# An embedding and interaction tower on one core: weight loads issued at once, and weight-only work moved to earlier iterations

## The diff under test

The loads of `wlt` no longer wait for unit 0's gathers but for `ld_wr`, the last load of the dense part. They are issued in another order and without waits between the first eleven: `wl` in two pieces of 1 MB, then the nine pieces for `wb` and `mw`; the 15 loads of rows still wait for `wb`'s pieces. Semaphores are split by queue order. `x_sums` moves from iteration 1 to iteration -1; `expand(0)`, `squares(0)`, `var_y(0)` and `scale_y(0)` move from iteration 0 to -1; `zx_weights` moves from iterations 3 and 4 (two parts each) to -1, -1, 0 and 1; `z_weights` moves from iteration 0 to -2, `merge_mask` from 0 to -1, `merged_scales` from 1 to 0, and the copies of `zx_weights` from 4 to 1. No work is added or removed.

```diff
@@ -63,7 +63,6 @@
 NM = PR // 2
 ZC = NM + 2
 NK = NM // 4
-N_MERGED = 4 + NM - 1
 KD = USED // P
 KR = DD // P
 KW = KD + KR
@@ -199,7 +198,8 @@
         ld_wl = [sem(f"ld_wl{h}") for h in range(2)]
         ld_wr = sem("ld_wr")
         dense_done, dense_ready, h1_added = sem("dense_done"), sem("dense_ready"), sem("h1_added")
-        placed, merged = sem("placed"), sem("merged")
+        placed, merged = [sem("placed0"), sem("placed1")], [sem("merged0"), sem("merged1")]
+        rows_placed = sem("rows_placed")
         idx_ready = sem("idx_ready")
         gathered = [sem(f"gathered{u}") for u in range(NU)]
         setup_v = sem("setup_v")
@@ -247,14 +247,14 @@
         V = numbered(
             "wsum1", "wmean1", "wsc", "selsum", "selmean", "selc", "g2", "sel0", "wvf", "wsum", "wsumsum",
             "wmean", "rest0", "part0", "left0", "part1", "left1", "part2", "xst", "xmv", "xinv", "xnmr", "bs9_0", "ws9_0", "bs9_1", "ws9_1",
-            "bs9_2", "ws9_2", "bs9_s1", "ws9_s1", "ws9r", "g31", "sel", "win0", "win1", "win2", "win3", "below",
-            "gibj", "gjbi", "gij", "mxi", "mxj", "mxs", "mxx", "mx", "gab", "gall", "gma", "gboth",
+            "bs9_2", "ws9_2", "bs9_s1", "ws9_s1", "ws9r", "g31", "sel", "gibj", "gjbi", "gij", "mxi", "mxj", "mxs", "mxx",
+            "mx", "win0", "win1", "win2", "win3", "below", "gab", "gall", "gma", "gboth",
             "gnone", "gmb", "mw0", "mw1", "mw2", "mw")
         PES = numbered(
             "wsct", "g", "x", "g31", "xt", "xs", "wx")
         AS = numbered(
-            "table", "wsce", "xstd", "xn", "xt", "xs", "m0", "m1", "m2", "m3",
-            "xrows", "wx0", "wx")
+            "table", "wsce", "xstd", "xn", "xt", "xs", "xrows", "wx0", "wx",
+            "m0", "m1", "m2", "m3")
         @block.sync
         def _(sp):
             sp.dma_start(rel[:, :, :, :], lookups).then_inc(ld_rel, 16)
@@ -266,25 +266,24 @@
             sp.dma_start(w1s[:, KD:KW, :], w1[:, KD:KW, :]).then_inc(ld_wr, 16)
 
 
-            sp.wait_ge(gathered[0], 16 * kof(0)[1])
+            sp.wait_ge(ld_wr, 16)
+            for h in range(2):
+                sp.dma_start(wl[:, 4 * h:4 * h + 4, :], wlt[:, 4 * h:4 * h + 4, :]).then_inc(ld_wl[h], 16)
             for q in range(4):
                 n, lo = (NK, NK) if q < 3 else (NK - 1, NK + 1)
                 at = PR * ((q + 1) % 4)
-                sp.dma_start(wb[PR * q:PR * q + PR, 0:n, :], wlt[at:at + PR, lo:lo + n, :]).then_inc(placed, 16)
-            sp.dma_start(wb[3 * PR:P, NK - 1, :], wlt[3 * PR:P, NG - 1, :]).then_inc(placed, 16)
+                sp.dma_start(wb[PR * q:PR * q + PR, 0:n, :], wlt[at:at + PR, lo:lo + n, :]).then_inc(placed[q % 2], 16)
+            sp.dma_start(wb[3 * PR:P, NK - 1, :], wlt[3 * PR:P, NG - 1, :]).then_inc(placed[0], 16)
             for q in range(4):
                 lo = 0 if q < 3 else 1
                 at = PR * ((q + 1) % 4)
-                sp.dma_start(mw[PR * q:PR * q + PR, 0:NK, :], wlt[at:at + PR, lo:lo + NK, :]).then_inc(merged, 16)
-            sp.wait_ge(placed, 16 * 5)
+                sp.dma_start(mw[PR * q:PR * q + PR, 0:NK, :], wlt[at:at + PR, lo:lo + NK, :]).then_inc(merged[q % 2], 16)
+            sp.wait_ge(placed[0], 16 * 3)
+            sp.wait_ge(placed[1], 16 * 2)
             for r in range(NM - 1):
                 at = PR * ((r + 1) % 4) + NM
                 sp.dma_start(wb[r:P:PR, 0:NK, :], wlt[at:at + NM, (r + 1) // 4, :].rearrange("(g q) d -> q g d", q=4)
-                             ).then_inc(merged, 16)
-            for h in range(2):
-                sp.dma_start(wl[:, NG // 2 * h:NG // 2 * (h + 1), :], wlt[:, NG // 2 * h:NG // 2 * (h + 1), :]
-                             ).then_inc(ld_wl[h], 16)
-                sp.wait_ge(ld_wl[h], 16)
+                             ).then_inc(rows_placed, 16)
             for c in range(KD):
                 if c:
                     sp.wait_ge(ld_w1, 16 * c)
@@ -524,6 +523,7 @@
             def x_sums():
                 pe.wait_ge(setup_a, AS["xt"])
                 pe.wait_ge(cleared, 3)
+                pe.wait_ge(dense_ready, KH)
 
                 pe.matmul(ph[64:65, 0:B], tt[:, 0, PR + 1:YC], tt[:, :, PR], start=True, stop=True).then_inc(setup_pe, 1)
 
@@ -548,13 +548,18 @@
             dense_rows(1)
             for i in range(-2, NU + 1):
                 t, k = i // UPT - 1, i % UPT
-                if 0 <= i < NU:
+                if 0 < i < NU:
                     expand_bias(i)
                     expand(i)
                 if 0 <= i - 1 < NU:
                     gram(i - 1)
                 if 0 <= i + 1 < NU:
                     contract(i + 1)
+                if i == -1:
+                    x_sums()
+                    expand_bias(0)
+                    expand(0)
+                    zx_weights(0)
                 if 0 <= t and k == 1:
                     flat_linear(t, 2)
                 if 0 < t and k == 2:
@@ -562,12 +567,12 @@
                     top2(t - 1, 3)
                 if 0 <= t and k == 3:
                     top1(t, 0)
-                if i in (3, 4):
-                    zx_weights(2 * i - 6)
                 if 0 <= i - 1 < NU:
                     shuffle(i - 1)
                 if 0 <= i + 2 < NU:
                     transposes(i + 2)
+                if -1 <= i <= 1:
+                    zx_weights(i + 2)
                 if 0 <= t and k == 1:
                     flat_linear(t, 3)
                 if 0 <= t and k == 2:
@@ -593,10 +598,6 @@
                 if 0 <= t and k == 3:
                     top1(t, 2)
                     top1(t, 3)
-                if i == 1:
-                    x_sums()
-                if i in (3, 4):
-                    zx_weights(2 * i - 5)
             flat_linear(NT - 1, 2)
             flat_linear(NT - 1, 3)
             flat_linear(NT - 1, 4)
@@ -747,7 +748,9 @@
             def scale_merged(g):
 
                 act.wait_ge(setup_v, V["gma"])
-                act.wait_ge(merged, 16 * N_MERGED)
+                act.wait_ge(merged[0], 16 * 2)
+                act.wait_ge(merged[1], 16 * 2)
+                act.wait_ge(rows_placed, 16 * (NM - 1))
                 act.activation(mw[:, g, :], mw[:, g, :], ACT.Copy, scale=gma[:, g:g + 1]).then_inc(setup_a, 1)
 
             act.dma_start(first[:, :, :, :], starts).then_inc(ld_first, 16)
@@ -757,21 +760,25 @@
             dense_copy(0)
             for i in range(-2, NU + 1):
                 t, k = i // UPT - 1, i % UPT
-                if i == 2:
-                    x_sums_copy()
-                if 0 <= i < NU:
+                if 0 < i < NU:
                     squares(i, 0)
                     squares(i, 1)
                 if 0 <= t and k == 2:
                     std_o(t)
                 if 0 <= i - 1 < NU:
                     zq_base(i - 1)
-                if 0 <= i < NU:
+                if 0 < i < NU:
                     std_y(i)
                 if 0 <= i + 1 < NU:
                     wt_copy(i + 1)
+                if i == -1:
+                    x_sums_copy()
+                    squares(0, 0)
+                    squares(0, 1)
                 if 0 <= i + 2 < NU:
                     embt_copy(i + 2)
+                if i == -1:
+                    std_y(0)
                 if i == -2:
                     dense_copy(1)
                     x_norm()
@@ -787,16 +794,15 @@
                 if i == -2:
                     x_affine()
                     dense_copy(2)
-                if i == -1:
                     dense_copy(3)
+                if i == 1:
+                    scale_x_rows()
+                    zx_weights_copy()
                 if i == 2:
                     scale_merged(0)
                     scale_merged(1)
                     scale_merged(2)
                     scale_merged(3)
-                if i == 4:
-                    scale_x_rows()
-                    zx_weights_copy()
             relu2(NT - 2)
             std_o(NT - 1)
             relu1_last(0)
@@ -1058,25 +1064,32 @@
                 t, k = i // UPT - 1, i % UPT
                 if 0 < t and k == 3:
                     y_copy(t - 1)
-                if 0 <= i < NU:
+                if 0 < i < NU:
                     var_y(i, 0)
                     var_y(i, 1)
+                if i == -1:
+                    var_y(0, 0)
+                    var_y(0, 1)
                 if 0 <= i - 1 < NU:
                     zq_merge(i - 1)
                 if 0 <= t and k == 2:
                     normalise(t)
-                if 0 <= i < NU:
+                if 0 < i < NU:
                     scale_y(i, 0)
                     scale_y(i, 1)
                 if 0 <= i + 2 < NU:
                     products(i + 2)
+                if i == -1:
+                    scale_y(0, 0)
+                    scale_y(0, 1)
+                if 0 <= i + 2 < NU:
                     scale_rows(i + 2)
                 if i == -2:
                     spread_wsi_rest()
+                    z_weights()
```

(5 more changed lines are left out.)

## The program it belongs to

```python
x = layer_norm(dense_t @ Wd.T, gd, bd)                       # 512 x 128
y = layer_norm(einsum('bnd,ed->bne', sparse_t, Ws), gs, bs)  # 512 x 26 x 128
y = layer_norm(einsum('bne,pn->bep', y, Wsi), gsi, bsi)      # 512 x 128 x 32
T = concatenate([x[:, None, :], swapaxes(y, 1, 2)], axis=1)  # 512 x 33 x 128
Z = einsum('bnd,bmd->bnm', T, T)
out = layer_norm(Z[:, TRIL_I, TRIL_J] @ Wl.T, gl, bl) * mask # 512 x 512, 384 in use
h = concatenate([out, r_dense_t], axis=1)
h = maximum(h @ W_top1 + b_top1, 0.0)
h = maximum(h @ W_top2 + b_top2, 0.0)
y = h @ W_top3
```

## Baseline

| | |
|---|---|
| time, median of 3 | 186.11 us (185.73 to 188.66) |
| time of the profiled execution, and its span | 188.76 us, 186.9 us |
| TensorE matmuls busy | 153.5 us (82%) |
| VectorE / ScalarE / GpSimd busy | 114.7 / 68.6 / 105.4 us |
| chain that ended last | TensorE 48%, VectorE 19%, GpSimd 11%, issue 8%, ScalarE 6%, DMA 5% |
| mean granted TensorE clock | 0.936 of full speed |
| gathers | 104, one each 1.25 us as a rule, median 2.5 us from issue to landing |

### Its profile

How to read it: one execution, slowest core, us unless ns; L and a number is a source line. 1 busy time by engine, 2 the same in 40 slices (tenths; PEclk the granted TensorE clock), 3 DMA queues, 4 the chain that set the end, 5 groups by cost and what they waited for, 6 DMA issues and landing times.

```text
span 186.9 us, 5288 instructions
## 1 busy us (share of the span) xinstructions
PE 153.5 (82%) x2211; PEld 103.7 (55%) x2211; DVE 114.7 (61%) x269; ACT 68.6 (37%) x184; POOL 105.4 (56%) x112
## 2 busy tenths in 40 slices
PE   0598906866694989899988989999998999879884
PEld 0474604444533655556566866766776667565573
DVE  0787800748678457936689783687877468860320
ACT  2006511513343372426443361534426235421121
POOL 6878877778777778778777777877840000000000
PEclk9999985578579699999999999999999999999999
DMA  5834993946545111111111111111110000000000
GB/s 166 319 90 113 207 196 80 214 114 181 157 118 162 32 23 32 21 32 28 31 25 30 32 21 32 32 27 27 28 25 4 0 4 4 0 5 4 0 0 0
DMA packets 6101, 12.21 MB, mean 65 GB/s; under 512 B 2349, under 2 KB 2605, under 8 KB 5598
## 3 DMA queue, kind: packets, MB, share of 16 engines
q1 hardware_dynamic: 2606, 8.41, 16.5%
q0 software_dynamic: 3328, 3.41, 9.2%
q10 hardware_dynamic: 144, 0.05, 0.1%
HBM read 11.87 MB, written 0.00 MB: 64 GB/s over the span
## 4 chain that ended last, share of the span: by engine, by line
PE 48%; DVE 19%; POOL 11%; issue 8%; ACT 6%; DMA 5%; ACTq 0%; DVEq 0%; POOLq 0%
POOL emb L312 11%; PE pq L339 8%; PE po L426 8%; DVE vary L835 4%; DMA emb<-table,idx 4%; PE pq L330 4%; PE pw L359 4%; PE pg L413 4%; PE pv L381 4%; PE ph L472 3%; PE ph L460 3%; PE pg L398 3%; PE ph L537 3%; ACT embt L626 3%; DVE prod L815 2%
## 5 line engine op out<-in xcount | busy, mean ns | idle before, releaser
L312 POOL DMA_INDIRECT emb<-table,idx x104 | 102.1, 982 | 32.2 <-issue 31.3
L835 DVE TENSOR_REDUCE vary<-sq 128x16 f32<-128x512 f32 x32 | 20.4, 678 | 11.2 <-ACT sq L643 11.1
L815 DVE TENSOR_TENSOR prod<-pq,emb 128x384 f32<-128x384 f32 (+1 forms) x16 | 9.5, 591 | 26.2 <-PE pq L339 17.0
L359 PE MATMUL pw<-sel,emb 128*128 128x192 f32 (+4 forms) x128 | 22.7, 322 | 1.1 <-DVE emb L827 1.1
L339 PE MATMUL pq<-g,embt 128*128 128x128 f32 x104 | 18.1, 320 | 6.2 <-ACT embt L626 6.2
L643 ACT ACTIVATE sq<-pv 128x512 f32<-128x512 f32 x32 | 17.3, 593 | 13.4 <-PE pv L381 13.3
L359 PEld LDWEIGHTS pw<-sel,emb 128*128 128x128 f32 x128 | 19.9, 198 | 3.9 <-DVE emb L827 2.9
L339 PEld LDWEIGHTS pq<-g,embt 128*128 128x128 f32 x104 | 14.9, 217 | 10.9 <-ACT embt L626 10.7
L845 DVE TENSOR_TENSOR tt<-pv,invy 128x512 f32<-128x512 f32 x32 | 20.6, 686 | 0.6
L398 PEld LDWEIGHTS pg<-tt 128*32 128x32 f32 x1024 | 11.8, 111 | 13.3 <-issue 12.6
L381 PE MATMUL pv<-wt,wvf 64*128 64x512 f32 x64 | 18.8, 668 | 0.0
(11 more groups left out here) (138 smaller groups left out, 204.5 us busy)
## 6 DMA issues: line engine op xcount, KB each, us to landing
wl<-wlt SPq DMA_DIRECT2D x2, 1024.0 KB, 8.2
emb<-table,idx POOLq DMA_INDIRECT x104, 2.5
mw<-wlt SPq DMA_DIRECT2D x4, 256.0 KB
wb<-wlt SPq DMA_DIRECT2D x3, 256.0 KB, 4.2
w1s<-w SPq DMA_DIRECT2D x3, 256.0 KB, 2.7
b_sb<-pack_b SPq DMA_DIRECT2D x1, 648.5 KB, 7.1
dts<-denset SPq DMA_DIRECT2D x1, 512.0 KB, 5.9
w1s<-w SPq DMA_DIRECT2D x1, 512.0 KB, 7.7
```

The lines of the kernel that those rows point to most:

```text
L312: pool.indirect_dma_start(emb[:, k, :], None, table, bass.IndirectOffsetOnAxis(ap=idx[:, k:k + 1], axis=0)).then_inc(gathered[u], 16)
L359: mm = pe.matmul(pw[(t * UPT + mm_) % 2][:, (lo - UR * mm_) * PR:(hi - UR * mm_) * PR], lhs, sel[:, c, lo - b0:hi - b0, :].rearrange("p j ...
L835: dve.tensor_reduce(vary[u % 2][:, s * UR:(s + 1) * UR], sq[:, s, :].rearrange("p (b q) -> p b q", q=PR), AX.X, ALU.add).then_inc(vary_rea ...
```

## On the chip

The kernel now needs 3.8% more time.

The changed kernel took 195.41 us (median of 4 runs, 192.91 to 196.78) beside 186.63 us for the kernel before (185.73 to 188.66). The ratio is 1.0377, with a 95% interval of 1.0293 to 1.0461: 3.8% slower, where 178 us was predicted. The profiled execution took 195.93 us, its span is 194.1 us.

The account below looks back on a forecast made before the run. Bounds: early gather waits on TensorE, then from about 40 us TensorE and the chain through VectorE. Gains of 3.4, 5, 2 and 2 us, taken as 12, were capped at 8: 186.1 - 8 = 178.1 us, range 174 to 184.

Parts of the forecast that it names:

- It moves the weight-only work into those gaps: Early TensorE waits for gathers, 5.39 us before unit 1's transposes and 1.44 us before unit 2's, would take the moved work.
- The four parts cost 6.9 us, I count 5: Iterations 3 and 4: taking away four `zx_weights` parts of 1.72 us each, 6.9 us, was counted as 5 us gained.
- A busier TensorE should keep more of its clock, worth perhaps 2 us: Early stretch with granted clock 0.65: filling TensorE's waits would keep the clock higher, a gain of perhaps 2 us.
- The loads: Units 0 and 1: 4 MB in flight delays their gathers, 2.7 us off the cap; unit 2's come about 2 us earlier.
- The slower outcome that I named: Loads hold unit 0's gathers and GpSimd back over 5 us, clock falls earlier: 185 us; chance of within 2% was 0.17.
- The 3.4 us of VectorE in iteration 0: VectorE's work between unit 2's scaling and the reduction at 46.46 us leaves the chain, a gain of 3.4 us.
- The cap of 8 us on the gain: GpSimd's last gathers limit the gain to 10.7 us, less 2.7 us for gathers delayed by the loads.

## Review

### Why the prediction was wrong

178 us was forecast, between 174 and 184, and 195.41 us was measured beside 186.63 us before, a ratio of 1.0377: 3.8% slower (interval 2.9 to 4.6%). The main cause is one of the moves: the four parts of `zx_weights`, the weight-only product on TensorE, now stand in the first iterations, ahead of or between a unit's transposes and its product with `g`, which VectorE waits for. With those parts alone put back into iterations 3 and 4 the kernel took 188.29 us, a ratio of 1.0083 to the kernel before in place of 1.0377: this move is 2.9 of the 3.8 points. All four parts together are 7.6 us of matmuls.

**"It moves the weight-only work into those gaps": the step that failed.** The gaps were TensorE's waits of 5.39 and 1.44 us for the rows of units 1 and 2. I took a gap in the trace before for a gap in the trace after. With the early loads unit 0's transposes start at 20.96 us and not at 16.00, so TensorE is behind and meets units 1 and 2 with their rows already there; it waits for gathers only at unit 0, for 5.25 us, ahead of all the moved work. What then sets the pace is a loop through TensorE, ScalarE and VectorE. The parts, 1.98, 1.88, 3.01 and 3.62 us long, went into it: VectorE's four waits for the product with `g` in that stretch add up to 13.9 us, against 7.4 us with the parts put back into iterations 3 and 4, and 4.9 us with all four, 6.7 us with three of them, in the early iterations but behind that product. That the gap closed is not the whole of it: with the loads held until unit 0's gathers were in, TensorE still waited 3.21 us for unit 1's rows, behind the first part; those rows came 3.4 us later than in the kernel before, and the changed kernel was 3.1% slower all the same.

**How much of it is the place inside the iteration.** With three of the parts moved behind the product with `g` and nothing else altered, the ratio fell from 1.0377 (1.0293 to 1.0461) to 1.0229 (1.0149 to 1.0309), about half of the move's cost, though the two intervals just touch; unit 4 started at 58.73 us in place of 66.45.

**"The four parts cost 6.9 us, I count 5": the size that was wrong, and its sign.** I read the time that a part has on the chain of waits as what its removal gives. The chain of the kernel before holds only three of the four, at 71.15, 76.24 and 82.11 us, 5.2 us together; the one at 66.66 us is not on it. And between the transposes of units 4 and 7, where all four had been, the changed kernel needs 29.4 us and the kernel with them put back 28.3. With 7 of the 8 matmuls left out of the kernel before altogether it took 189.6 us, 1.2% (0.4 to 2.0%) more than with them. One part had run while TensorE would otherwise wait for VectorE's copy into `zq`, which `merge_weights` (2.74 us) delays; without it TensorE waits 2.76 us there, and four matmuls soon behind take 3.62 us in place of 1.88, at a granted clock of 0.50 in place of 1.00. The one execution of four that kept a mean clock of 0.945 took 187.31 us, as much as the kernel before: the removal gave nothing, and its loss goes with the clock, as far as four executions show. The Trainium skill's page "TensorE: Matmul & The Clock Gate", section "HAM oscillation — how this bites in real kernels", describes a kernel whose matmul bursts fall back to the lower clock after waits between them, there waits for DMAs. The trace agrees in the effect, 3.62 against 1.88 us, here behind a wait for VectorE. The changed kernel too has a lowered clock near there: between 64 and 72 us it is 0.63 to 0.74 in the traces of all four kernels with the four parts early, and 1.00 in those of the three that have them whole in iterations 3 and 4. The place (1.5 points) and this loss (1.2 points) together come near the 2.9 points; that they add up so was not tested, and the fit may be luck.

**"A busier TensorE should keep more of its clock, worth perhaps 2 us": half right.** Early the granted clock rose, 0.89 in place of 0.65 between 24 and 32 us. Between 64 and 72 us it stood at 0.67 in place of 1.00. Busy time of TensorE's matmuls is 154.5 us as against 153.5, though the work is the same.

**The loads: right in direction, small, and not the cause.** I expected unit 0's rows to be late and unit 2's to be 2 us early. The last of unit 0's gathers, issued at 13.69 us, took 7.23 us to arrive, where the median is 2.5. With the loads alone changed unit 0 started 4.6 us late and unit 2 2.2 us early, and the kernel took 186.79 us beside 187.41, a ratio of 0.996. The Trainium skill's page "DMA: Bandwidth & Descriptors", section "Issuing engines are not separate DMA queues", says that transfers started by different engines run on the same 16 DMA engines and interleave. The trace agrees: the gathers, issued by GpSimd, were held up by loads that SyncE issued. The slower outcome that I named, loads that hold unit 0 back by over 5 us and end at 185 us, had nearly the right delay (4.96 us) and the wrong reason: nearly the same delay (4.6 us), with the loads alone changed, ended at 186.79 us. Holding the same loads until unit 0's gathers are in does not help: unit 0 starts at 16.49 us, but a gather of unit 1 then takes 10.63 us to arrive, and the changed kernel took 193.08 us.

**The 3.4 us of VectorE in iteration 0.** What VectorE did between unit 2's scaling and the next reduction was taken as 3.4 us gained. It did leave, but `merged_scales` moved in from iteration 1: VectorE still needs 3.0 us there (from 50.05 to 53.09 us). In iteration 1, which `merged_scales` left, the reduction then waits 1.68 us for ScalarE, and from unit 3's transposes to unit 4's the changed kernel needs 11.1 us, the kernel before 10.4.

**The cap of 8 us on the gain, set by when GpSimd has issued its last gathers, never came into play**, since nothing was gained that it could cap.

**What is left.** Against the kernel with the loads alone changed (0.996), the one with all moves but `zx_weights` stands at 1.0083: the other moves, `x_sums`, `expand(0)` and what follows it, VectorE's setup, and a copy of ScalarE (`dense_copy(3)`, from iteration -1 to -2), cost 1.2 points between them. In the latter's timeline the 2.08 us matmul of `x_sums` stands ahead of unit 1's transposes, and the contraction of unit 1 waits 3.51 us for VectorE, which first scales unit 0's result. Which of these moves costs it was not isolated.

### What to carry to other kernels

A wait seen in one trace is free room only if the change leaves it where it is: when the same change also shifts the arrival that caused it, work out first where the engine will stand. Filler belongs behind the instruction that another engine waits for, not between it and its inputs; here three groups of matmuls moved behind that instruction were worth about 1.5 points. And work that runs while its engine would wait for another can be free where it stands, even on the chain of waits: leave it out once to see what it costs, before moving it.

### What the runs showed of the hardware

Leaving out 7 of 8 matmuls (by estimate 6.6 us, 7/8 of the 7.6 us that they are busy) made a kernel slower, by 1.2%. TensorE's granted clock was 0.98 to 1.00 from 64 to 76 us, with a wait of 1.88 us that ended at 67.96 us. After a wait of 2.76 us that ended at 76.91 us it was 0.50 between 78 and 84 us, and four matmuls took 3.62 us in place of 1.88. In the kernel before, where the wait was filled, it stayed at 1.00. The clock's effect also differs between executions of one program: of the kernel with all four parts behind the product with `g`, the execution of 186.27 us had a mean clock of 0.963 and one of 191.28 us had 0.937. Loads in flight held up gathers that another engine issued: 7.23 us to arrive for the last gather of unit 0 with 4 MB of loads issued around it, 10.63 us for one of unit 1 with the same loads issued 5 us later, where the median is 2.5 us.
